# A sum over eight states taken in two f32r halves, its followers one unit later, and trims of set-up and last chain

## The chip, the cores and the metric

The kernel runs on one core of one Trainium2 chip. The metric is the device time of one execution in microseconds (us); of several runs the median is given. The engines are TensorE (PE in the rows, its weight loads PEld), VectorE (DVE), ScalarE (ACT), GpSimd (POOL) and the DMA queue of SyncE (SP). Each engine takes its own instructions strictly in order and waits on semaphores for the others.

## The reference

Eight batch items of 256 tokens by 128 features pass one after the other through four stages. Cut to the formulas, and in one line each:

```python
# 1 conditional experts: 8 gated + 1 shared, weights (128, 512), (128, 512), (512, 128)
y = sum_e coef[b, e] * (silu(h @ Wg[e]) * (h @ Wu[e])) @ Wd[e]
# 2 retention, 16 heads of 8, decay gamma_h, causal
ret = ((Q @ K.T / sqrt(8)) * gamma_h ** (t - s)) @ V          # s <= t
x2 = x + (layernorm(ret) * silu(y @ Wgate + bg)) @ Wo + bo
# 3 masked softmax pooling over the tokens, scores from tanh(x2 @ W1 + b1) @ v
p = softmax(where(mask, scores, -1e30)) @ x2
# 4 attention of 16 heads over the 8 items of a token, layernorm, router, one of 8 experts, layernorm
out = transformer_block(p)
```

## The kernel before

Everything lies transposed, features on the partitions. **The first stage** is cut into 18 units for each item (9 experts, two halves of 512 hidden columns each). For unit n TensorE computes a gate block (`pg`) and an up block (`pu`), ScalarE takes silu of the gate (L796), VectorE multiplies by coefficient and up (`hidden`, L989), and the product is split in two f32r numbers: `h_hi` (a copy in f32r, mostly ScalarE, L729) and `h_lo` (the rest, VectorE, L974). Three units later TensorE takes the down block into `acc`. Each block is six matmuls (two column blocks, each high by high, low by high, high by low; L304 to L306), which keeps float precision with f32r operands. Item 0 (`batch(0, first=True)`) also splits the weights, and its first `PLAIN` units take the down block in plain float with no `h_lo`. Items 1 to 7 run in a loop, `Fori(1, B)`.

**The second and third stage of item b-1, "the chain"**, are laid between the units of item b by hand: `chain(n, ...)` on every engine says what is issued in unit n, and `batch` where in the unit it stands. The last item's chain (`batch(B, last=True)`) runs alone, with filler matmuls (`fill`, `keep_busy`) on TensorE. Retention is computed as a scan: for each of the 8 dimensions of a head, V is spread over the partitions by a selecting matmul, multiplied by K (`outer`, `kv`), scanned with the decay (`scan`, L1016, two states an instruction, four instructions m = 0 to 3 in units 4 to 7) and multiplied by Q (`query_states` on GpSimd, L508). TensorE then sums the eight products (`gather_out`, L1505) with a selecting matrix `gather_w`, whose entries also subtract the mean (L1505, 8 plain float matmuls, two rows of the trace each). In unit 8 this stands between the gate and the up block (`states_out`). What comes out, the centred retention in `r1`, is released by `cen_ready`.

**Behind that sum** stand: `cenT` and its square `sqT` on ScalarE (L760, L761, unit 8, ahead of that unit's silu), the variance matmul on TensorE (L1539, end of unit 8), the reciprocal root by Newton steps on VectorE (`rstd_begin`, `rstd_end`, unit 9, with `hidden` of unit 9 between the two, and then `diag`, L1052), its broadcast on TensorE (L1544, unit 11, the "middle" part of `chain`), the two steps of `gated_norm` on VectorE (L1034, L1035), and the output projection in unit 12 (L1548). GpSimd also multiplies `gammaT` by `cenT` (`scale_norm`, L515), computes the masks of stage 3 (`mask_of`) and the early scores of stage 4 (`early_scores`, longer from item to item).

The fourth stage ("the tail") begins when the last chain is done. The semaphore waits that the prediction speaks of are in the code below: `qs_done`, `cen_ready`, `rstd_step`, `kvqg_ready`, `scaled_done`.

## Time and profile before

| what | value |
|---|---|
| median of 3 runs | 615.71 us (612.36 to 616.46) |
| profiled execution, its own time | 612.51 us |
| its span, first to last instruction | 610.7 us |
| item 0 (0 to 54.5 us) | 54.5 us |
| an item of the loop (161.3 to 214.5 us) | 53.2 us |
| chain of the last item (430 to 475 us) | 45.0 us |
| tail (475 to 610.7 us) | 135.7 us |

How to read it: a row of the timeline gives the start in us from the span's start, how long it took, engine, line, operation, what it writes and reads, how many like it follow at once, and in brackets how long the engine had been idle and who released it. Matmuls are pipelined: each shows some 0.28 us, while starts lie 0.12 us apart, so starts are what to compare. A row that groups by line takes all instructions of one line and shape: busy time, mean of one, idle time before them and who ended it.

### The profile page before, as it was taken

The page shows a single profiled execution, that of the slowest core. Times are in us where ns is not written, and L with a number is a line of the kernel's source. Part 1 is how long each engine was busy: PE and PEld are TensorE (multiplying, and loading weights), DVE is VectorE, ACT ScalarE, POOL GpSimd, SP SyncE. Part 2 cuts the span into 40 slices and gives each one's busy share as a digit, 9 for nine tenths or more (in the row PEclk, how much of TensorE's full clock was granted, in tenths as well). Part 3 has the DMA queues.
Part 4 walks back from the last instruction along what each step waited for, and adds up shares of the span by engine and source line. Part 5 has one row for each costly group of instructions (what it writes and reads, how often), then busy time and mean ns, then how long its engine had stood idle before and what let it go on. Part 6 is the DMA issues. An engine that isn't in the chain of part 4 may idle for free.

```text
span 610.7 us, 11041 instructions
## 1 busy us (share of the span) xinstructions
PE 559.8 (92%) x3866; PEld 496.7 (81%) x3866; DVE 487.6 (80%) x906; ACT 284.7 (47%) x527; POOL 269.6 (44%) x237
## 2 busy tenths in 40 slices
PE   8987999999999999999999998989769788999993
PEld 8887989989998998999899888979645666666762
DVE  3698977788898878879887888888666999877475
ACT  6674546536554653654455354536212025533441
POOL 2754214042323605253462527263682756859122
PEclk9999999999999999999999999999996899988998
DMA  8910000100100110110012011102570000000001
GB/s 305 341 53 2 1 2 19 43 1 26 52 0 0 34 60 0 43 69 0 0 52 77 0 52 43 43 0 60 183 283 1 0 2 0 1 0 2 1 19 52
DMA packets 17433, 29.29 MB, mean 48 GB/s; under 512 B 1394, under 2 KB 11898, under 8 KB 17410
## 3 DMA queue, kind: packets, MB, share of 16 engines
q1 hardware_dynamic: 17410, 29.00, 13.5%
q8 instruction: 12, 0.20, 0.1%
q14 instruction: 11, 0.09, 0.0%
HBM read 23.36 MB, written 5.64 MB: 47 GB/s over the span
## 4 chain that ended last, share of the span: by engine, by line
PE 55%; DVE 26%; issue 10%; POOL 5%; ACT 2%; DMA 1%; DVEq 1%; SPq 0%; ACTq 0%; POOLq 0%
PE pu L304 4%; PE pu L306 4%; PE pu L305 4%; DVE state L1016 4%; PE pg L304 4%; DVE h_lo L974 4%; POOL state L508 4%; PE acc L304 4%; PE pg L306 4%; PE pg L305 4%; PE acc L305 3%; PE acc L306 3%; PE r L1711 2%; DVE kv L1024 2%; DVE ring_dve L384 2%
## 5 line engine op out<-in xcount | busy, mean ns | idle before, releaser
L989 DVE SCALAR_TENSOR_TENSOR hidden<-hidden,coef,pu 128x512 f32<-128x512 f32 x144 | 106.1, 740 | 58.2 <-PE pu L306 31.4
L796 ACT ACTIVATE hidden<-pg 128x512 f32<-128x512 f32 x144 | 85.2, 597 | 113.1 <-PE pg L306 104.3
L974 DVE TENSOR_TENSOR h_lo<-hidden,h_hi 128x512 fp32r<-128x512 f32 x136 | 126.3, 930 | 0.9
L508 POOL TENSOR_TENSOR state<-state,qT 128x512 f32<-128x512 f32 x31 | 43.2, 1393 | 140.8 <-DVE state L1016 140.8
L729 ACT ACTIVATE h_hi<-hidden 128x512 fp32r<-128x512 f32 x122 | 76.5, 627 | 43.2 <-DVE hidden L989 43.2
L304 PE MATMUL acc<-h_hi,w_hi 128*128 128x256 f32 x272 | 80.2, 295 | 7.3 <-DVE h_lo L974 7.2
L304 PE MATMUL pg<-x_hi,w_hi 128*128 (+1 forms) x270 | 81.2, 301 | 0.0
L304 PE MATMUL pu<-x_hi,w_hi 128*128 (+1 forms) x270 | 77.9, 288 | 0.5 <-DVE hidden L989 0.5
L305 PE MATMUL acc<-h_lo,w_hi 128*128 128x256 f32 x272 | 76.9, 283 | 0.0
L306 PE MATMUL acc<-h_hi,w_lo 128*128 128x256 f32 x272 | 76.8, 283 | 0.0
L305 PE MATMUL pu<-x_lo,w_hi 128*128 (+1 forms) x270 | 76.3, 283 | 0.0
L306 PE MATMUL pu<-x_hi,w_lo 128*128 (+1 forms) x270 | 76.3, 283 | 0.0
L306 PE MATMUL pg<-x_hi,w_lo 128*128 (+1 forms) x270 | 76.3, 282 | 0.0
L305 PE MATMUL pg<-x_lo,w_hi 128*128 (+1 forms) x270 | 76.2, 282 | 0.0
L304 PEld LDWEIGHTS acc<-h_hi,w_hi 128*128 128x128 f32 x272 | 52.1, 191 | 8.9 <-DVE h_lo L974 8.5
L304 PEld LDWEIGHTS pg<-x_hi,w_hi 128*128 128x128 f32 x270 | 51.3, 190 | 5.5 <-issue 5.2
L304 PEld LDWEIGHTS pu<-x_hi,w_hi 128*128 128x128 f32 x270 | 51.7, 191 | 1.1 <-DVE hidden L989 0.9
L305 PEld LDWEIGHTS acc<-h_lo,w_hi 128*128 128x128 f32 x272 | 52.1, 192 | 0.4
L306 PEld LDWEIGHTS acc<-h_hi,w_lo 128*128 128x128 f32 x272 | 52.1, 191 | 0.0
L305 PEld LDWEIGHTS pu<-x_lo,w_hi 128*128 128x128 f32 x270 | 51.7, 192 | 0.2
L306 PEld LDWEIGHTS pu<-x_hi,w_lo 128*128 128x128 f32 x270 | 51.7, 192 | 0.0
L305 PEld LDWEIGHTS pg<-x_lo,w_hi 128*128 128x128 f32 x270 | 51.4, 190 | 0.3
(249 smaller groups left out, 1290.1 us busy)
## 6 DMA issues: line engine op xcount, KB each, us to landing
qkvp_scratch<-stage SPq DMA_DIRECT2D x7, 512.0 KB, 2.6
att<-qkvp_scratch SPq DMA_DIRECT2D x2, 1792.0 KB, 11.8
w_raw_third<-experts SPq DMA_DIRECT2D x2, 768.0 KB, 6.5
w_raw_fourth<-experts SPq DMA_DIRECT2D x2, 768.0 KB, 6.6
w_raw<-experts SPq DMA_DIRECT2D x2, 768.0 KB, 6.6
kq<-qkvp_scratch SPq DMA_DIRECT2D x2, 768.0 KB, 5.0
kq<-qkvp_scratch SPq DMA_DIRECT2D x2, 640.0 KB, 4.2
x_sb<-xT SPq DMA_DIRECT2D x9, 128.0 KB, 2.6
```

The lines of the kernel that those rows point to most:

```text
L304: pe.matmul(dst, l_hi, m_hi, start=start, stop=False)
L305: pe.matmul(dst, l_hi, m_lo, start=False, stop=False)
L306: return pe.matmul(dst, l_lo, m_hi, start=False, stop=stop)
L384: eng.tensor_tensor(slot.rearrange("p (s h d) -> p s h d", h=H, d=DH), att3(j)[:, :, 2 * P:3 * P].rearrange("p s (h d) -> p s h d", d=DH), ...
L508: nc.gpsimd.tensor_tensor(s, s, qT[:, :].unsqueeze(1).broadcast_to((P, 2, T)), ALU.mult).then_inc(qs_done, 1)
L729: nc.scalar.activation(h_hi[:, s:s + 2 * T], hidden[:, s:s + 2 * T], ACT.Copy).then_inc(hi_done, 1)
L796: nc.scalar.activation(hidden[:, s:s + 2 * T], pg[n % 2][:, :], ACT.Silu).then_inc(silu_done, 1)
L974: vec.tensor_tensor(h_lo[:, s:s + 2 * T], hidden[:, s:s + 2 * T], h_hi[:, s:s + 2 * T].bitcast(F32), ALU.subtract).then_inc(lo_done, 1)
L989: vec.scalar_tensor_tensor(out=hidden[:, s:s + 2 * T], in0=hidden[:, s:s + 2 * T], scalar=coef[:, bass.ds(b * NE + n // 2, 1)], in1=pu[n % ...
L1016: vec.tensor_tensor_scan(state[:, m * 512:m * 512 + 512], const[:, K_DECAY:K_DECAY + 512], kv[:, s:s + 512], 0.0, ALU.mult, ALU.add).then_ ...
L1024: vec.tensor_tensor(kv[:, s:s + 512].rearrange("p (a t) -> p a t", a=2), src[:, :].rearrange("p (a t) -> p a t", a=2), kT[:, :].unsqueeze( ...
L1711: last = mmul((acc, r0)[g % 2][:, q * P:(q + 1) * P], he[:, at:at + P], w2_sb[:, e * P:(e + 1) * P], start=False, stop=(e == E - 1 and q = ...
```

## The change

For items 1 to 7 the product by Q is split in two f32r halves: after GpSimd's product of state pair m, ScalarE copies it to `qs_hi` (`query_high`, end of units 5 to 8) and GpSimd subtracts to `qs_lo` (`query_low`, one product later). The sum over the states takes both halves by `gather_w`, itself in f32r: 16 f32r matmuls in place of 8 plain ones, the first two pairs at the end of unit 8, the other two between gate and up of unit 9. `cenT`, `sqT`, the variance matmul and the Newton steps stand one unit later than before (9, 9, 10); the broadcast (11) and the projection (12) stay. GpSimd's products now also wait for `qkv_sent`, since `qs_hi` lies over the previous item's `stage`.

Beside that: `PLAIN` is 10, VectorE's set-up of masks and counts in item 0 moves from units 13 to 17 to units 7 to 11, K and V are projected ahead of Q and the gate with a release of their own and with the high part first, and in the last chain `kv` lies in PSUM, `diag` is made by ScalarE, `gammaT` by VectorE directly from `r1`, `w1_lo` ahead of the last early scores, and fillers are moved. The last chain keeps the plain sum.

```diff
-PLAIN = 8
+PLAIN = 10
...
             def query_states(pb, last=False):
                 pool.wait_ge(q_done, pb + 1)
+                if pb >= 1:
+                    pool.wait_ge(qkv_sent, 16 * pb)
                 for m in range(3 if last else 4):
...
                                             ALU.mult).then_inc(qs_done, 1)
+                    if m >= 1 and not last:
+                        query_low(pb, m - 1)
+                if not last:
+                    query_low(pb, 3)
+
+            def query_low(pb, m):
+                pool.wait_ge(qs_hi_done, 4 * pb + m + 1)
+                at = slice(m * 512, m * 512 + 512)
+                nc.gpsimd.tensor_tensor(qs_lo[:, at], state[:, at], qs_hi[:, at].bitcast(F32),
+                                        ALU.subtract).then_inc(qs_lo_done, 1)
...
             query_states(LAST, last=True)
+            pool.wait_ge(w1_hi_done, 1)
+            nc.gpsimd.tensor_tensor(w1_lo[:, :], w1_raw[:, :], w1_hi[:, :].bitcast(F32), ALU.subtract).then_inc(w1_lo_done, 1)
             early_scores(2 * LAST - 2)
-            scale_norm(LAST)
...
+            def query_high(pb, m):
+                act.wait_ge(qs_done, 4 * pb + m + 1)
+                at = slice(m * 512, m * 512 + 512)
+                nc.scalar.activation(qs_hi[:, at], state[:, at], ACT.Copy).then_inc(qs_hi_done, 1)
...
                 if n == 3:
-                    act.wait_ge(kvqg_ready, b)
+                    act.wait_ge(kv_ready, b)
...
-                if n == 8:
+                if n == 9:
                     act.wait_ge(cen_ready, b)
...
+                if n == 9 and last:
+                    g = nw[:, 3 * JT:4 * JT]
+                    act.wait_ge(rstd_step, pb * (RSTEPS + JT) + RSTEPS)
+                    for j in range(JT):
+                        nc.scalar.activation(diag[:, j * P:(j + 1) * P], ident[:, :], ACT.Copy,
+                                             scale=g[:, j:j + 1]).then_inc(rstd_step, 1)
...
-                    ahead = not first and n == 9
+                    ahead = not first and n == 10
...
+                    if 5 <= n <= 8 and not first and not last:
+                        query_high(b - 1, n - 5)
...
-                if n == 13:
+                if n == 7:
                     dve.wait_ge(ld_small, 64)
...
+            def kv_slot(m, last):
+                return pg[m % 2][:, :] if last else kv[:, m % 2 * 2 * T:(m % 2 + 1) * 2 * T]
...
+                        if n == 10 and last:
+                            dve.wait_ge(sq_done, b)
+                            dve.wait_ge(gammaT_done, b)
+                            vec.tensor_tensor(gammaT[:, :], gammaT[:, :], r1[:, 0:T], ALU.mult).then_inc(scaled_done, 1)
-                        if n == 9:
+                        if n == 10:
                             rstd_begin(b, b - 1)
...
-                    if n == 9 and not first:
-                        rstd_end(b - 1)
+                    if n == 10 and not first:
+                        rstd_end(b - 1, last)
...
+                    if plain:
+                        last = mmul(out, sel.bitcast(F32), state[:, at], start=(d == 0), stop=(d == DH - 1))
+                    else:
+                        mmul(out, sel, qs_hi[:, at], start=(d == 0), stop=False)
+                        last = mmul(out, sel, qs_lo[:, at], start=False, stop=(d == DH - 1))
...
                 if n == 2:
+                    fill(pb, 2)
+                    pe.wait_ge(cond_hi, b)
+                    kv_of = ((WK, r0[:, 0:T]), (WV, r0[:, T:2 * T]))
+                    for k, (at, dst) in enumerate(kv_of):
+                        mmul(dst, p_hi[:, at:at + P], c_hi[:, :], start=(k == 0), stop=False)
+                        mmul(dst, p_lo[:, at:at + P], c_hi[:, :], start=False, stop=False)
                     pe.wait_ge(cond_lo, b)
+                    for k, (at, dst) in enumerate(kv_of):
+                        last = mmul(dst, p_hi[:, at:at + P], c_lo[:, :], start=False, stop=(k == 1))
+                    last.then_inc(kv_ready, 1)
...
-                if n == 8:
+                if n == 9:
                     fill(pb, 1)
                     pe.wait_ge(sq_done, b)
...
                 if n == 15:
-                    fill(pb, 5)
+                    fill(pb, 3)
...
-                    if n == 8 and not first:
-                        states_out(b, b - 1)
+                    if n == 9 and not first:
+                        states_out(b, b - 1, 2, 4)
...
+                    if n == 8 and not first:
+                        states_out(b, b - 1, 0, 2)
```

How the instructions of the loop now stand, at three places. First ScalarE, from unit 8's silu to unit 10's, before:

```order
L796 ACTIVATE hidden<-pg 128x512 [waits lo_done]
L729 ACTIVATE h_hi<-hidden 128x512 [waits down_done,h_done]
L760 ACTIVATE cenT<-r 128x256 [waits cen_ready]
L761 ACTIVATE sqT<-r 128x256
L788 REGISTER_ALU
L796 ACTIVATE hidden<-pg 128x512 [waits lo_done,g_ready]
```

The silu at its head is unit 7's and the one at its foot unit 8's. With the change:

```order
L833 ACTIVATE hidden<-pg 128x512 [waits lo_done]
L751 ACTIVATE h_hi<-hidden 128x512 [waits down_done,h_done]
L755 REGISTER_ALU
L757 ACTIVATE qs_hi<-state 128x512 [waits qs_done]
L790 ACTIVATE cenT<-r 128x256 [waits cen_ready]
L791 ACTIVATE sqT<-r 128x256
```

Here the head is unit 8's silu. `cenT` has moved from ahead of unit 8's silu to ahead of unit 9's, and the last `qs_hi` stands right ahead of it.

Second GpSimd, the products of one item, before:

```order
L508 TENSOR_TENSOR state<-state,qT 128x512 [waits state_done] x3
L515 TENSOR_TENSOR gammaT<-cenT,gammaT 128x256 [waits gammaT_done,cen_done]
L558 TENSOR_TENSOR kq<-kq 128x128 [waits ld_kq]
L560 TENSOR_TENSOR kq<-kq 128x2x128 [waits early_step]
L562 TENSOR_TENSOR kq<-kq 128x64x4 [waits early_step]
```

and with the change:

```order
L520 TENSOR_TENSOR state<-state,qT 128x512 [waits state_done,qkv_sent,q_done]
L520 TENSOR_TENSOR state<-state,qT 128x512 [waits state_done]
L531 TENSOR_TENSOR qs_lo<-state,qs_hi 128x512 [waits qs_hi_done]
L520 TENSOR_TENSOR state<-state,qT 128x512 [waits state_done]
L531 TENSOR_TENSOR qs_lo<-state,qs_hi 128x512 [waits qs_hi_done]
L520 TENSOR_TENSOR state<-state,qT 128x512 [waits state_done]
L531 TENSOR_TENSOR qs_lo<-state,qs_hi 128x512 [waits qs_hi_done] x2
L538 TENSOR_TENSOR gammaT<-cenT,gammaT 128x256 [waits gammaT_done,cen_done]
```

Four subtractions now stand between and behind the four products, the last two behind the last product.

Third VectorE, the start of the Newton steps, before:

```order
L989 SCALAR_TENSOR_TENSOR hidden<-hidden,coef,pu 128x512
L974 TENSOR_TENSOR h_lo<-hidden,h_hi 128x512 [waits hi_done] x2
L995 TENSOR_SCALAR nw<-r 128x2 [waits var_ready]
L1011 ISA
L996 TENSOR_SCALAR r<-nw 128x2 [waits rstd_step]
```

and with the change:

```order
L1016 TENSOR_TENSOR h_lo<-hidden,h_hi 128x512 [waits hi_done]
L1028 REGISTER_ALU
L1031 SCALAR_TENSOR_TENSOR hidden<-hidden,coef,pu 128x512 [waits u_ready,silu_done]
L1016 TENSOR_TENSOR h_lo<-hidden,h_hi 128x512 [waits hi_done]
L1037 TENSOR_SCALAR nw<-r 128x2 [waits var_ready]
L1053 ISA
```

Before, the first step follows `h_lo` of unit 8 with `hidden` of unit 9 behind it. Now `hidden` and `h_lo` of unit 9 stand ahead of it, and `h_lo` of unit 8 ahead of those.

## Rows read from the trace of the kernel before

**Rows 1.** Busy time by stage: us, busy and count of each engine, clock, DMA.

```profile
0.00:54.50 54.50, 45.30 (x321) 42.46 (x322) 37.63 (x54) 34.53 (x60) 30.75 (x29) 1.00 0.53 196
...
161.30:214.50 53.20, 52.35 (x400) 49.45 (x400) 44.67 (x76) 27.58 (x53) 19.32 (x22) 1.00 0.08 25
...
430.00:475.00 45.00, 35.06 (x145) 24.13 (x144) 28.30 (x48) 8.14 (x19) 23.47 (x19) 0.89 0.42 158
```

**Rows 2.** Groups by line in the loop, 54.5 to 430 us: busy, mean; idle, releaser.

```profile
L1505 PE MATMUL r<-state,gather_w 128*128 128x256 f32 x112 | 27.2, 385 | 5.6 <-POOL state L508 5.6
...
L1544 PE MATMUL r<-diag,ones 128*128 128x256 f32 x14 | 4.7, 416 | 1.5 <-DVE diag L1052 1.5
```

**Rows 3.** Timeline of TensorE, item 3: gate of unit 8 to broadcast.

```profile
180.38 0.28 PE L304 MATMUL pg<-x_hi,w_hi 128*128 x1
...
181.10 2.75 PE L1505 MATMUL r<-state,gather_w 128*128 128x256 f32 x12
184.66 1.13 PE L1505 MATMUL r<-state,gather_w 128*128 128x256 f32 x4 [0.81 <-POOL state L508]
185.44 0.47 PE L304 MATMUL pu<-x_hi,w_hi 128*128 x1
...
193.35 0.70 PE L1544 MATMUL r<-diag,ones 128*128 128x256 f32 x2
```

**Rows 4.** Timeline of GpSimd: a subtraction, products of item 3, one of the last.

```profile
5.96 1.28 POOL L493 TENSOR_TENSOR w_lo<-w_raw,w_hi 128x512 fp32r<-128x512 f32 x1 [4.99 <-ACT w_hi L710]
...
176.87 1.30 POOL L508 TENSOR_TENSOR state<-state,qT 128x512 f32<-128x512 f32 x1 [2.36 <-DVE state L1016]
180.53 1.65 POOL L508 TENSOR_TENSOR state<-state,qT 128x512 f32<-128x512 f32 x1 [2.36 <-DVE state L1016]
183.34 1.27 POOL L508 TENSOR_TENSOR state<-state,qT 128x512 f32<-128x512 f32 x1 [1.17 <-DVE state L1016]
...
446.45 2.09 POOL L508 TENSOR_TENSOR state<-state,qT 128x512 f32<-128x512 f32 x1 [1.16 <-DVE state L1016]
```

**Rows 5.** Timeline of VectorE, item 3, units 0 to 7.

```profile
163.01 0.68 DVE L974 TENSOR_TENSOR h_lo<-hidden,h_hi 128x512 fp32r<-128x512 f32 x1
...
177.35 1.36 DVE L974 TENSOR_TENSOR h_lo<-hidden,h_hi 128x512 fp32r<-128x512 f32 x1
...
179.24 1.21 DVE L1016 TENSOR_TENSOR_SCAN state<-const,kv 128x512 f32<-128x512 f32 x1
...
181.61 1.65 DVE L1016 TENSOR_TENSOR_SCAN state<-const,kv 128x512 f32<-128x512 f32 x1
```

**Rows 6.** Timeline of ScalarE, item 3, behind the sum.

```profile
185.83 0.38 ACT L760 ACTIVATE cenT<-r 128x256 f32<-128x256 f32 x1 [3.48 <-PE r L1505]
...
186.37 0.61 ACT L796 ACTIVATE hidden<-pg 128x512 f32<-128x512 f32 x1
186.85 0.64 ACT L729 ACTIVATE h_hi<-hidden 128x512 fp32r<-128x512 f32 x1
```

**Rows 7.** Timeline of VectorE, item 3, Newton steps to `diag`.

```profile
189.88 0.14 DVE L995 TENSOR_SCALAR nw<-r 128x2 f32<-128x2 f32 x1
...
191.00 0.75 DVE L989 SCALAR_TENSOR_TENSOR hidden<-hidden,coef,pu 128x512 f32<-128x512 f32 x1 [0.20 <-DVE r L1002]
...
192.82 0.48 DVE L1052 TENSOR_SCALAR diag<-ident,nw 128x128 f32<-128x128 f32 x2
```

**Rows 8.** Groups by line in item 0, TensorE from 42, VectorE from 39.5 to 54.3 us.

```profile
L304 PE MATMUL acc<-h_hi,w_hi 128*128 128x256 f32 x6 | 2.0, 334 | 5.4 <-DVE h_lo L974 5.4
...
L946 DVE CAST itf<-it_bc 128x8 f32<-128x8 int32 x1 | 1.3, 1267 | 0.0
```

**Rows 9.** Timeline of VectorE in the last chain.

```profile
442.08 1.86 DVE L1016 TENSOR_TENSOR_SCAN state<-const,kv 128x512 f32<-128x512 f32 x1
...
454.12 1.27 DVE L1052 TENSOR_SCALAR diag<-ident,nw 128x128 f32<-128x128 f32 x2
...
457.88 0.42 DVE L1034 TENSOR_TENSOR lnT<-gammaT,r 128x256 f32<-128x256 f32 x1 [2.50 <-issue]
```

More of the change, by code:

```diff
@@ L101, in build @@
         kv = sb("kv", 2 * 2 * T)
+        state_at = place["at"]
         state = sb("state", DH * T)
+        place["at"] = state_at
+        qs_lo = sb("qs_lo", DH * T, F32R)
         assert place["at"] <= raw_end
@@ L141, in build @@
         gammaT = sb("gammaT", T)
+        early_at = place["at"]
         cenT = sb("cenT", T)
@@ L757, in chain @@
                                          scale=col[:, C_BETA:C_BETA + 1]).then_inc(betaT_done, 1)
-                if n == 8:
+                if n == 9:
                     act.wait_ge(cen_ready, b)
-                    nc.scalar.activation(cenT[:, :], r1[:, 0:T], ACT.Copy).then_inc(cen_done, 1)
+                    if not last:
+                        nc.scalar.activation(cenT[:, :], r1[:, 0:T], ACT.Copy).then_inc(cen_done, 1)
                     nc.scalar.activation(sqT[:, :], r1[:, 0:T], ACT.Square).then_inc(sq_done, 1)
+                if n == 9 and last:
[4 more added lines that the diff above has]
+                                             scale=g[:, j:j + 1]).then_inc(rstd_step, 1)
                 if n == 10 and last:
@@ L1050, in rstd_end @@
                     newton(st, h, a, c, g_ret, g if k == NEWTON - 1 else g_ret)
-                for j in range(JT):
-                    vec.tensor_scalar(diag[:, j * P:(j + 1) * P], ident[:, :], g[:, j:j + 1], None,
-                                      ALU.mult).then_inc(rstd_step, 1)
+                if not last:
+                    for j in range(JT):
+                        vec.tensor_scalar(diag[:, j * P:(j + 1) * P], ident[:, :], g[:, j:j + 1], None,
+                                          ALU.mult).then_inc(rstd_step, 1)
             def store_qkv(b, pb, j, last):
@@ L1496, in gather_out @@
             def gather_out(pb, m):
+                plain = isinstance(pb, int)
                 fill(pb, (6, 3, 3, 0)[m])
-                if isinstance(pb, int) and m == 3:
+                if plain and m == 3:
                     pe.wait_ge(qs_last, 1)
+                elif plain:
+                    pe.wait_ge(qs_done, 4 * pb + m + 1)
                 else:
-                    pe.wait_ge(qs_done, 4 * pb + m + 1)
+                    pe.wait_ge(qs_lo_done, 4 * pb + m + 1)
                 for a in range(2):
@@ L1504, in gather_out @@
                     d = 2 * m + a
-                    last = mmul(r1[:, 0:T], gather_w[:, d * P:(d + 1) * P], state[:, d * T:(d + 1) * T],
-                                start=(d == 0), stop=(d == DH - 1))
-                return last
-            def states_out(b, pb):
-                pe.wait_ge(betaT_done, b)
-                for m in range(4):
+                    out, sel, at = r1[:, 0:T], gather_w[:, d * P:(d + 1) * P], slice(d * T, (d + 1) * T)
+                    if plain:
[3 more added lines that the diff above has]
+                        last = mmul(out, sel, qs_lo[:, at], start=False, stop=(d == DH - 1))
@@ L1513, in states_out @@
+                return last
+            def states_out(b, pb, first_m, end_m):
+                if first_m == 0:
+                    pe.wait_ge(betaT_done, b)
+                for m in range(first_m, end_m):
                     last = gather_out(pb, m)
-                last.then_inc(cen_ready, 1)
+                if end_m == 4:
+                    last.then_inc(cen_ready, 1)
             def chain(n, b, pb, middle=False):
                 if n == 2:
+                    fill(pb, 2)
[4 more added lines that the diff above has]
+                        mmul(dst, p_lo[:, at:at + P], c_hi[:, :], start=False, stop=False)
@@ L1521, in chain @@
                         last = project(i, dst)
-                    last.then_inc(kvqg_ready, 1)
+                    last.then_inc(qg_ready, 1)
                 if n == 3:
@@ L1604, in batch @@
                         down(b * UNITS, b, UNITS - LAG)
+                    if last and n == 0:
+                        pe.wait_ge(h_done, B * UNITS - 1)
+                        keep_busy(5, pu[0])
                     if n < 2 and not first:
```

66 lines of the change are left out of this document (35 added, 31 removed).

## The prediction, made blind

> **What bounds the kernel now.** First the busy time by stage [rows 1]: in an item of the loop TensorE is busy 52.35 of 53.20 us at full granted clock, while ScalarE and GpSimd are busy half of it or less. So seven of the eight items are bound by TensorE, and a change there counts as far as it takes away work or waits of that engine. The last chain is another thing: TensorE is busy 35 of 45 us, much of it with fillers, so what counts there is the length of the chain through all engines. Then the groups by line inside the loop [rows 2], for what TensorE waits for: the sum over the states (L1505) costs it 5.6 us of waiting for GpSimd in seven items, 0.8 us each, and the broadcast (L1544) 1.5 us, 0.2 us each. The second number is small but says most: TensorE arrives at the broadcast just when VectorE's `diag` is ready. The chain from the sum to the broadcast has no slack. Last the timelines of one item, engine by engine [rows 3 to 7], to walk the change through.
>
> **The sum itself.** From 181.10 to 185.44 us TensorE is at L1505 [rows 3], 4.34 us with 0.81 us of waiting, so 3.53 us of work. The six matmuls of the gate ahead of it take 180.38 to 181.10, 0.12 us each. Sixteen f32r matmuls at that rate are 1.92 us. Work saved: 1.61 us an item; with the wait, 2.42 us, 17 us over seven items. That would be the gain if nothing else moved.
>
> **When the last half is there.** GpSimd's four products become eight instructions; a subtraction of that shape to f32r takes 1.28 us [rows 4], a product 1.27 to 1.30. VectorE and GpSimd get in each other's way. `h_lo` takes 0.68 us alone; the one at 177.35 takes 1.36 and ends at 178.71, 0.54 us after the product of 176.87 ended at 178.17. The scan at 181.61 ends at 183.26, 1.08 us after the product of 180.53; alone it takes 1.21 [rows 4, 5]. In the other direction the product of 446.45 takes 2.09 us, about 0.8 longer, beside a scan. So whoever comes second waits for the whole instruction of the other.
>
> With that, item 3 in this trace's times: the first subtraction waits for the `h_lo` ending at 178.71 and ends near 179.85; the third scan, asked for at 179.24, then ends near 180.95, not 180.45; the third product ends at 182.65; the last scan at 183.75; the second subtraction waits for that scan and ends at 184.9; the last product lets an `h_lo` pass and ends at 186.5, not 184.61; the last copy on ScalarE takes 0.64 us beside the third subtraction, which lets another `h_lo` pass and ends at 188.2; the last one ends at 189.5. TensorE's own order (gate, up and down of unit 8, half the sum, gate of unit 9, 0.72 us each block and 0.96 us each half of the sum) would be through the sum at 185.2. It waits until 189.55 and is through at 190.0, against 185.44 now. Lower bound, if nothing collided: the last product at 184.61, copy 0.64, subtraction 1.28, two states 0.5: 187.05. Earlier is excluded, since the scans ahead are VectorE's and none is removed. Upper bound: each subtraction as long as the longest product row, 2.09, some 1.5 us later than my walk. I take 190.0, since rows show the collisions one by one.
>
> The Trainium skill, "SBUF — State Buffer", section "SBUF: two separate sides", calls the port pair that VectorE and GpSimd share an exclusive lock, held for the whole instruction. By that rule the sum over the parts is the one forecast here; without it, it would be rival A's.
>
> **From the sum to the broadcast.** Now: `cenT` starts at 185.83, 0.39 us after TensorE went on, and `diag` ends at 193.30, 7.5 us later [rows 3, 6, 7]; TensorE fills it with three units' blocks and comes to the broadcast at 193.35. With the change `cenT` stands ahead of unit 9's silu, and unit 9's `h_lo` ahead of the Newton steps, so the chain is: `cenT` to silu 0.54, to `h_hi` 0.48, `h_hi` 0.64, `h_lo` 0.68, `hidden` 0.75, `h_hi` of unit 9 0.64, its `h_lo` 0.68, five steps 1.12 (189.88 to 191.00), `hidden` and the rest 2.30 (191.00 to 193.30): 7.8 us. Nothing in it became shorter, but TensorE's cover did: the broadcast stayed in unit 11, so seven blocks and the variance matmuls, 5.4 us, lie between, where 7.9 us lay. TensorE comes at 195.4 and waits until 190.0 + 0.25 + 7.8 = 198.05, some 2.6 us. Behind it (units 11 to 17, 0 to 3) the order is unchanged and TensorE is busy, so nothing is given back.
>
> Loop: 198.05 against 193.35 is +4.7 us. GpSimd's early scores, now behind the later `gammaT`, fall on the two `h_lo` of that chain; they fall on two `h_lo` now, too, but under cover. I add 0.3: **+5.0 us an item, +35 us** in seven. Bounds: with the sum at 187.05, broadcast at 195.1, +1.75 an item, +12; upper +6.5, +45.
>
> **Item 0.** In its last 12 us TensorE waits 5.4 us for `h_lo` [rows 8], because VectorE does the set-up there, whose small instructions take up to 1.27 us beside GpSimd's masks. Moved to units 7 to 11 they meet GpSimd's weight halves, but VectorE no longer has two `h_lo` there, and TensorE does plain down blocks without waiting. From unit 13 on VectorE has some 2 us of work in TensorE's 2.16 us a unit, so the waits should go. The two plain blocks cost about 0.15 us each. I take **-5 us**; bounds -3 (set-up makes a wait of its own earlier) and -6.
>
> **Last chain.** K and V ahead of Q and gate, high part first: six matmuls and the cover of `c_lo`, -1.2. `kv` in PSUM: the scan at 442.08 takes 1.86 instead of 1.21 [rows 9], two more such collisions follow, 0.65 each: -1.9. `sqT` first: -0.3. `diag` on ScalarE: 1.27 beside GpSimd becomes about 0.65, -0.6. `gammaT` no longer behind GpSimd's early scores: `lnT` starts at 457.88, `diag` ended at 455.39, and the broadcast takes 0.70 [rows 3], so 1.7 us less a semaphore: -1.6. Pooling matmul first and two fillers less: -1.1. Against it: `w1_lo` now waits for ScalarE's weight copy and the early scores come later, beside VectorE's scores: +0.5. Together **-6 us**, bounds -3.5 and -7.5. The tail behind is unchanged.
>
> **Sum.** 612.5 (the profiled execution's own time) + 35 - 5 - 6 = 636.5; I say **637 us**. The median of the runs before is 615.7, half a per cent above that execution; from there the same sum gives 640.
>
> **Rivals.** A: *the new GpSimd work does not collide*. Then the lower bound holds, +12 - 11, 614 us: no change. Against it, every row of an `h_lo` or scan that begins under a product is long by just the rest of that product. Half-way cases give 620 to 626. Chance 0.16.
>
> B, the other side: *TensorE is relieved because the halves are in time*. Place: the last two pairs of the sum, unit 9. It decides at 185.2: if the last `qs_lo` is done by then, TensorE does not wait there, the broadcast comes at 185.4 + 7.8 = 193.2, where it is now, and item 0 and the last chain remain: 612.5 - 1 - 11 = 600 us. If the chain to the broadcast were covered too, seven times 2.42 us come on top: 584. For it: the work saved is real, and units 5 to 8 have room on ScalarE. Against it: the last product alone ends at 184.61. Chance 0.07.
>
> C: *the clock falls in the new waits*. The loop would have waits of about 4 and 2.6 us in each item. Item 0, with its waits of 5.4 us in 12, kept a granted clock of 1.00; the last chain, which waits all through, had 0.89 [rows 1]. At 0.89 in the loop, 51 us of work an item become 57, +44 us: 680. Chance 0.04. The Trainium skill, "TensorE: Matmul & The Clock Gate", section "HAM oscillation — how this bites in real kernels", says that a kernel whose matmuls pause again and again can pay for a throttled clock at each pause; by that rule it would be this rival.
>
> **The numbers.** My forecast has 0.70, its own range 627 to 648; A 0.16, B 0.07, C 0.04; 0.03 is for what I have not seen. The range goes down to A's 612 and up to 648, and leaves out B, C and a part of A. About 1% (some 6 us) is what a measurement of this kernel can tell from no change. Faster by over 1%: B, 0.07, and a little of A: 0.08. Within 1%: most of A, 0.13. Slower: the rest, 0.79.
>
> **What would show it.** In the changed profile the group of the sum should wait for GpSimd's `qs_lo` by 3 to 5 us an item, not 0.8, and the broadcast for `diag` by 2 to 3 us, not 0.2; items should lie 58 us apart, not 53.2, at clock 1.00; the subtractions should show 1.3 to 2.1 us. Item 0 should end near 49.5, with hardly a wait for `h_lo`; the last chain should take 39 us. It would be wrong if the broadcast waited less than 1 us (then VectorE's chain is shorter than I count), or if the last `qs_lo` came within 2 us of the last product.

## The result: slower, 647.1 us against 614.1

The changed kernel takes 647.13 us (median of 4 runs, 645.34 to 650.77), the kernel before, beside it, 614.06: 1.054 times, 95% interval 1.047 to 1.061. The forecast was 637 in a range of 612 to 648, so the median lies just inside.

Where the time went is read from busy time by stage. The boundaries are TensorE's: first gate block of item 1, last matmul on `plT` of item 7 and of the last chain. The same stages before were 53.98, 377.06, 40.67 and 138.99 us. The changed kernel (us of the stage, busy time and count of PE, PEld, DVE, ACT, POOL, granted clock, DMA):

```profile
0.00:50.74 50.74, 46.94 (x312) 44.30 (x313) 34.04 (x52) 33.99 (x59) 27.49 (x26) 1.00 0.59 210
50.74:468.68 417.94, 371.11 (x2789) 350.04 (x2787) 320.69 (x525) 208.48 (x400) 194.82 (x166) 0.97 0.08 25
468.68:506.47 37.79, 29.90 (x133) 20.85 (x131) 25.19 (x43) 8.31 (x19) 21.55 (x16) 0.91 0.50 189
506.47:643.60 137.13, 113.09 (x643) 83.76 (x641) 110.61 (x286) 49.30 (x77) 76.22 (x58) 0.96 0.03 8
```

Item 0 gained 3.2 us, the last chain 2.9, the tail 1.9; the loop lost 40.9. In the loop TensorE's busy time grew by 4 us only, though that of the sum fell from 27.2 to 22.9; the rest is waiting. Groups by line in the loop (busy, mean | idle ahead, who ended it), to be held against [rows 2]:

```profile
L313 PE MATMUL pu<-x_hi,w_hi 128*128 x252 | 73.4, 291 | 7.2 <-DVE hidden L1031 7.2
L1562 PE MATMUL r<-qs_hi,gather_w 128*128 128x256 f32 x56 | 19.0, 356 | 18.6 <-POOL qs_lo L531 18.6
L1611 PE MATMUL r<-diag,ones 128*128 128x256 f32 x14 | 5.4, 472 | 18.4 <-DVE diag L1097 18.4
L531 POOL TENSOR_TENSOR qs_lo<-state,qs_hi 128x512 fp32r<-128x512 f32 x28 | 48.2, 1731 | 0.0
```

The sum waits 18.6 us (5.6 before), the broadcast 18.4 (1.5 before), the up block 7.2. GpSimd is never idle ahead of a subtraction: it is late by its own queue. The timeline of GpSimd in item 3:

```profile
188.11 1.63 POOL L520 TENSOR_TENSOR state<-state,qT 128x512 f32<-128x512 f32 x1 [1.16 <-DVE state L1061]
189.71 2.20 POOL L531 TENSOR_TENSOR qs_lo<-state,qs_hi 128x512 fp32r<-128x512 f32 x1
191.87 1.74 POOL L520 TENSOR_TENSOR state<-state,qT 128x512 f32<-128x512 f32 x1
193.56 2.95 POOL L531 TENSOR_TENSOR qs_lo<-state,qs_hi 128x512 fp32r<-128x512 f32 x2
```

The last product, 1.27 us before [rows 4], begins late behind a subtraction of 2.20 and takes 1.74 itself; two subtractions follow. On TensorE, same item:

```profile
195.33 0.39 PE L1562 MATMUL r<-qs_hi,gather_w 128*128 128x256 f32 x1 [1.91 <-POOL qs_lo L531]
205.30 1.22 PE L1611 MATMUL r<-diag,ones 128*128 128x256 f32 x2 [2.52 <-DVE diag L1097]
206.54 0.42 PE L314 MATMUL acc<-h_lo,w_hi 128*128 128x256 f32 x1
206.75 0.41 PE L315 MATMUL acc<-h_hi,w_lo 128*128 128x256 f32 x1
```

After the wait for `diag` starts lie 0.21 us apart instead of 0.12. The stretch by itself has the lower of the two clock levels:

```profile
205.30:211.00 5.70, 5.70 (x23) 5.36 (x23) 2.19 (x4) 1.42 (x3) 0.00 (x0) 0.50 0.00 0
```

The whole path round an item, worked out from the timelines: start of the first scan, start of the last scan, end of the last product, end of the last subtraction, start of `cenT`, start of the broadcast, first scan of the next item (us, mean over items 1 to 7; the three right-hand columns are experiments told below; a dash where that step is not there):

| stretch | before | changed | trims alone | plain sum later | high half twice |
|---|---|---|---|---|---|
| first to last scan | 9.75 | 10.29 | 9.76 | 9.77 | 9.78 |
| to last product | 2.98 | 4.41 | 2.99 | 2.99 | 3.01 |
| to last subtraction | - | 2.90 | - | - | - |
| to `cenT` | 1.22 | 1.04 | 1.22 | 3.05 | 1.50 |
| to the broadcast | 7.88 | 8.46 | 7.88 | 8.47 | 8.47 |
| to the next first scan | 31.72 | 32.27 | 31.54 | 33.01 | 33.41 |
| sum | 53.56 | 59.37 | 53.39 | 57.28 | 56.16 |

The change costs 5.81 us an item: 4.68 until the sum is done, 0.58 from there to the broadcast, 0.55 behind it.

### The profile page after: what moved, and what is told of

Same layout as the page of the kernel before. It is cut to its first block, busy times and chain, and to the rows that moved or that the text cites. A ratio compares the mean times of both kernels' runs of the same rounds, so it can differ in the third digit from the quotient of the medians.

```text
span 643.6 us, 11149 instructions
## 1 busy us (share of the span) xinstructions
PE 561.0 (87%) x3867; PEld 499.0 (78%) x3867; DVE 490.5 (76%) x903; ACT 300.1 (47%) x555; POOL 320.1 (50%) x264
## 4 chain that ended last, share of the span: by engine, by line
PE 47%; DVE 28%; issue 12%; POOL 9%; ACT 3%; DVEq 1%; ACTq 0%; POOLq 0%
POOL qs_lo L531 4%; DVE state L1061 4%; POOL state L520 4%; PE pu L315 3%; PE pu L313 3%; PE pu L314 3%; PE pg L313 3%; PE pg L315 3%; PE pg L314 3%; PE acc L313 3%; PE acc L314 3%; PE acc L315 2%; DVE h_lo L1016 2%; DVE hidden L1031 2%; DVE atn L1185 2%
## 5 line engine op out<-in xcount | busy, mean ns | idle before, releaser
L520 POOL TENSOR_TENSOR state<-state,qT 128x512 f32<-128x512 f32 x31 | 45.6, 1472 | 119.4 <-DVE state L1061 119.4
L751 ACT ACTIVATE h_hi<-hidden 128x512 fp32r<-128x512 f32 x120 | 75.2, 626 | 51.4 <-DVE hidden L1031 51.3
L314 PE MATMUL pu<-x_lo,w_hi 128*128 (+1 forms) x270 | 77.8, 288 | 0.0
L313 PEld LDWEIGHTS pu<-x_hi,w_hi 128*128 128x128 f32 x270 | 53.3, 198 | 8.6 <-DVE hidden L1031 8.6
L314 PEld LDWEIGHTS pu<-x_lo,w_hi 128*128 128x128 f32 x270 | 53.4, 198 | 0.0
L315 PEld LDWEIGHTS pu<-x_hi,w_lo 128*128 128x128 f32 x270 | 53.2, 197 | 0.0
L315 PEld LDWEIGHTS pg<-x_hi,w_lo 128*128 128x128 f32 x270 | 52.4, 194 | 0.0
```

What stands on the lines that cost most here:

```text
L313: pe.matmul(dst, l_hi, m_hi, start=start, stop=False)
L314: pe.matmul(dst, l_hi, m_lo, start=False, stop=False)
L315: return pe.matmul(dst, l_lo, m_hi, start=False, stop=stop)
L520: nc.gpsimd.tensor_tensor(s, s, qT[:, :].unsqueeze(1).broadcast_to((P, 2, T)), ALU.mult).then_inc(qs_done, 1)
L751: nc.scalar.activation(h_hi[:, s:s + 2 * T], hidden[:, s:s + 2 * T], ACT.Copy).then_inc(hi_done, 1)
```

## Experiments

The expectations took item 0's last gate block for the loop's first. Where they say 420.3 us of loop and 5.5 us gained in item 0, 417.9 and 3.2 are right.

**1. The trims alone.** The sum and its followers as before, in the loop:

```diff
-                    if n == 9 and not first:
-                        states_out(b, b - 1, 2, 4)
+                    if n == 8 and not first:
+                        states_out(b, b - 1, 0, 4)
...
-                        mmul(out, sel, qs_hi[:, at], start=(d == 0), stop=False)
-                        last = mmul(out, sel, qs_lo[:, at], start=False, stop=(d == DH - 1))
+                    last = mmul(out, sel.bitcast(F32), state[:, at], start=(d == 0), stop=(d == DH - 1))
```

> The changed kernel with the sum over the states as it was before in all eight items: plain float, all of it in unit 8, its followers in units 8, 8 and 9, no halves. The trims of item 0 and of the last chain, and K and V ahead of Q and the gate, stay. My theory: the whole loss lies in the loop (from 377.1 to 420.3 us, +43), and comes of the halves and the later followers alone; the rest gave 5.5 us in item 0 and 4.8 behind the loop. So the loop should be back at 377 us, the granted clock at 1.00, and the time at 612.5 - 10 = 602 (600 to 605). Rival: some of the loop's loss comes of what stays (projections in another order, tiles at other addresses). Then the loop stays above 384 us and the time above 609.

Measured: 604.25 us, 0.982 of before (0.975 to 0.989): faster than both kernels. Loop and waits:

```profile
48.73:424.96 376.23, 366.27 (x2789) 346.33 (x2787) 318.06 (x525) 193.56 (x372) 144.53 (x139) 1.00 0.08 27
...
L1548 PE MATMUL r<-state,gather_w 128*128 128x256 f32 x112 | 27.2, 385 | 5.7 <-POOL state L517 5.7
L1596 PE MATMUL r<-diag,ones 128*128 128x256 f32 x14 | 4.7, 416 | 1.5 <-DVE diag L1088 1.5
```

The loop is that of before, wait for wait. So the halves and the later followers cause the whole loss.

**2. Plain sum, but later.** No halves; places of the sum and its followers as changed.

```diff
-                        mmul(out, sel, qs_hi[:, at], start=(d == 0), stop=False)
-                        last = mmul(out, sel, qs_lo[:, at], start=False, stop=(d == DH - 1))
+                    last = mmul(out, sel.bitcast(F32), state[:, at], start=(d == 0), stop=(d == DH - 1))
```

> The changed kernel with no halves: the sum in plain float, but in the new places (two pairs at the end of unit 8, two between gate and up of unit 9), and cenT, the variance and the Newton steps one unit later, the broadcast in unit 11 as before. My theory: the later followers alone cost the cover between sum and broadcast. Counted in the times of item 3 of the kernel before, TensorE is through the sum at 186.8, diag comes at 186.8 + 0.25 + 7.8 = 194.9, TensorE at 192.2, so it waits 2.6 us there; +1.5 us an item, and with the trims 612.5 - 10 + 10.5 = 613 (610 to 618). Rival 1: the places cost nothing and only the subtractions on GpSimd do: 602 and no wait at the broadcast. Rival 2: the granted clock falls whenever TensorE waits that long: 0.97 or less and 618 to 625.

Measured: 630.77 us. The group of the broadcast:

```profile
L1596 PE MATMUL r<-diag,ones 128*128 128x256 f32 x14 | 7.1, 602 | 21.3 <-DVE diag L1088 21.3
```

The wait is there, 3.0 us an item instead of 2.6, and none at the sum. But the loop took 403.3 us, 27 more than with the trims alone, where I had expected 10.5 and rival 2 at most 23: of the 3.9 us an item, 1.84 came until the sum was done (1.36 expected; the up block waits 3.5 us for `hidden` in all), 0.59 up to the broadcast and 1.47 behind it, where six items in seven are longer; the mean of the broadcast's matmuls is 602 ns, 416 at full clock. Rival 2's mechanism held, and its price was higher than it said.

**3. Newton steps back in unit 9.**

```diff
-                        if n == 10:
+                        if n == (10 if last else 9):
                             rstd_begin(b, b - 1)
...
-                    if n == 10 and not first:
+                    if n == (10 if last else 9) and not first:
                         rstd_end(b - 1, last)
```

> The changed kernel with the Newton steps of the loop back in unit 9, ahead of hidden of unit 9 (as in the kernel before they stood behind h_lo of unit 8 and ahead of hidden of unit 9). Halves and places of the sum as changed. My theory: the wait of 2.6 us at the broadcast comes of VectorE doing hidden and h_lo of unit 9 ahead of the steps. diag should come some 6.0 us behind the sum instead of 8, TensorE waits 0.5 to 1 us there, 1.5 to 2 us an item are won: 645.5 - 12 = 633 (629 to 637), a little less if the clock comes back too. The wait for the last qs_lo stays. Rival: the wait at the broadcast moves to the up block or to h_lo (TensorE then waits there for VectorE), and the time stays above 640.

Measured: 628.74 us.

```profile
L1562 PE MATMUL r<-qs_hi,gather_w 128*128 128x256 f32 x56 | 19.0, 356 | 19.2 <-POOL qs_lo L531 19.1
L1611 PE MATMUL r<-diag,ones 128*128 128x256 f32 x14 | 5.3, 460 | 2.7 <-DVE diag L1097 2.7
```

The broadcast's wait fell from 18.4 to 2.7 us and the sum's stayed: two separate causes. `cenT` to broadcast fell from 8.46 to 6.28 us in the mean. The gain, 18 us, is larger than expected: this stretch gave 15, and the one behind the broadcast (31.89 us) another 2.7.

**4. The high half twice, no subtraction.**

```diff
-                    if m >= 1 and not last:
-                        query_low(pb, m - 1)
-                if not last:
-                    query_low(pb, 3)
...
-                        last = mmul(out, sel, qs_lo[:, at], start=False, stop=(d == DH - 1))
+                        last = mmul(out, sel, qs_hi[:, at], start=False, stop=(d == DH - 1))
```

> The changed kernel without the subtraction on GpSimd: the sum takes the high half twice (the low half of the products is left out), so that TensorE has the same 16 matmuls an item and ScalarE the same copies. My theory: the last half is late through the four subtractions on GpSimd, in order behind one another and shut out by VectorE's instructions. Without them the last copy is there at about 185.3 in the times of item 3 of the kernel before, TensorE is through the sum at 185.8 to 186.3 instead of 190.0, and only the wait of 2.6 us at the broadcast is left: 645.5 - 28 = 617, and 610 to 620 with what the clock gives back. Rival: the copies on ScalarE, or the falling clock, are what costs; then 635 or more.

Measured: 623.76 us. The sum no longer waits, scans and products are those of before (table), and `cenT` comes 4.35 us earlier an item. Of these 30 us the loop kept 22:

```profile
L1607 PE MATMUL r<-diag,ones 128*128 128x256 f32 x14 | 7.0, 591 | 21.3 <-DVE diag L1093 21.3
```

The broadcast's matmuls now take 591 ns in the mean, 472 in the changed kernel, so more of them run at the lower clock, and the stretch behind it is 1.14 us an item longer than there, 8 us in all. So the subtractions make the sum late, and the clock took a quarter of the gain.

**5. Fillers in the two waits.** The fillers in `r1` overwrite `betaT`, the bias of the norm, so the right bias is missing from this kernel's results.

```diff
+                    if m == 2:
+                        keep_busy(6, r0)
                     pe.wait_ge(qs_lo_done, 4 * pb + m + 1)
...
+                    if not isinstance(pb, int):
+                        keep_busy(8, r1)
                     pe.wait_ge(rstd_step, b * (RSTEPS + JT))
```

> The changed kernel with fillers on TensorE in the loop's two waits: 6 matmuls of 512 columns ahead of the wait for the third half of the sum (into r0, 1.3 us in a wait of 1.9), and 8 ahead of the broadcast (into r1, 1.8 us in a wait of 2.5). My theory: of the 43 us that the loop lost, 12 or more are matmuls at half the granted clock behind these two waits. With the fillers the granted clock of the loop should be 0.99 to 1.00 instead of 0.97, and the time 645.5 - 12 = 633 (629 to 637). Rival: the clock falls for another reason, or what it costs lies beside the waits anyway; then the clock stays at 0.97 or the time above 641.

Measured: 643.47 us.

```profile
49.78:463.63 413.85, 385.16 (x2887) 358.54 (x2885) 320.40 (x525) 208.43 (x400) 195.25 (x167) 1.00 0.07 25
```

The clock rose to 1.00 as expected, but the loop gained 4.1 us, not 12. I had turned the mean clock of 0.97 into time for the whole loop; a slow matmul costs only where no wait follows that takes it up. The trace of the changed kernel shows it: behind the broadcast the clock was lower in items 3 and 5 alone. In items 1, 4, 6 and 7 it was lower in the sum or right behind it, ahead of the wait for `diag`. Items 1 and 6 of the changed kernel:

```profile
78.40:81.70 3.30, 3.20 (x13) 2.91 (x14) 0.00 (x0) 0.72 (x3) 1.53 (x3) 0.50 0.00 0
378.80:382.10 3.30, 3.30 (x17) 3.30 (x17) 1.68 (x2) 1.58 (x4) 2.84 (x3) 0.50 0.00 0
```

There `cenT` came at most 0.48 us later, and the stretch behind the broadcast was no longer than before (32.03 and 33.26 us against 32.12 and 33.55). With the fillers one such stretch was left in the loop, behind the broadcast of item 5:

```profile
322.40:325.70 3.30, 3.30 (x18) 3.30 (x17) 2.19 (x4) 0.67 (x2) 0.00 (x0) 0.50 0.00 0
```

From there to the next first scan item 5 still took 33.96 us (31.73 before). The lower clock is thus worth some 4 to 6 us of the changed kernel's 41, an estimate from the 4.1 us given back and the 2.2 that item 5 kept; the rest are the waits.

**6. Plain sum later with the Newton steps back.** Experiments 2 and 3 together.

> The plain sum in the new places (two pairs at the end of unit 8, two between gate and up of unit 9) with cenT and the variance in unit 9, but the Newton steps back in unit 9 as well: both waits of TensorE addressed, no halves. My theory: TensorE is through the sum at 186.8 in the times of item 3 of the kernel before and does not wait for the last product; diag comes 6.0 us behind, 0.5 us after TensorE; an item takes 0.5 us less than before and the clock stays at 1.00: loop 373 us, time 600 (596 to 604). Rival: the later places cost by themselves (up block or hidden late, some 0.5 us an item as in the run with the plain sum later): 605 to 612.

Measured: 607.19 us, loop 377.9: the rival. The sum does not wait, the broadcast 3.9 us in all, but the up block 4.0 us for VectorE's `hidden`: with two pairs of the sum no longer ahead of it in unit 8 it comes up before VectorE is done, so moving the sum only moved the wait.

**7. Halves for the first two pairs.**

```diff
-                    if m >= 1 and not last:
+                    if m in (1, 2) and not last:
                         query_low(pb, m - 1)
-                if not last:
-                    query_low(pb, 3)
```

> As the run with plain sum and Newton steps back in unit 9, but the first two pairs of states, and they alone, in halves: two copies on ScalarE and two subtractions on GpSimd an item, both ahead of the last product; the last two pairs in plain float. My theory: the halves that are in time save 0.8 us of TensorE's work an item and nothing waits for them, so the loop comes to 368 us and the time to 594 (589 to 600). Rival: the two subtractions push the scans and with them the last product back by a microsecond or more (as the walk of the prediction has it, 0.5 to 1.9 us); then TensorE waits for the last product instead and the time is 600 to 608.

Measured: 609.50 us, 1.5 above the rival's range, and its mechanism held by half. First to last scan takes 10.29 us and the last product 4.41 from there, as in the changed kernel: in both, these two subtractions are the ones that stand ahead of the last product. But TensorE does not wait for that product. It waits for the second subtraction, and more for VectorE's `hidden`, which stands behind a delayed scan:

```profile
L313 PE MATMUL pu<-x_hi,w_hi 128*128 x252 | 73.6, 292 | 7.8 <-DVE hidden L1029 7.6
L1561 PE MATMUL r<-qs_hi,gather_w 128*128 128x256 f32 x28 | 8.0, 308 | 3.2 <-POOL qs_lo L529 3.2
```

The first of these waits was 4.0 us in experiment 6.

**8. The subtractions on VectorE**, two each at the end of units 7 and 8, Newton steps in unit 9.

```diff
+                    if n in (7, 8) and not first and not last:
+                        query_low(b - 1, 2 * (n - 7))
+                        query_low(b - 1, 2 * (n - 7) + 1)
```

> The run with the Newton steps back in unit 9 (628.7 us), with the four subtractions on VectorE instead of GpSimd: two at the end of unit 7 and two at the end of unit 8. My theory: the last half is late because GpSimd has eight instructions in a row, each shut out by one of VectorE's; on VectorE the last subtraction is there about 1.5 us after the last product (copy 0.64, subtraction 0.68). The wait for the halves falls from 2.7 us an item to 1 or less, the broadcast waits as little as there, the clock comes back: 628.7 - 14 - 6 = 609 (603 to 615). Rival: VectorE has no room for four more instructions there, hidden and h_lo come late and TensorE waits for them instead: 620 or more.

Measured: 621.51 us, in the rival's range but not by its mechanism: the up block waits less for `hidden` than in experiment 3 (4.0 us, there 7.6). The wait at the sum did not fall:

```profile
L1561 PE MATMUL r<-qs_hi,gather_w 128*128 128x256 f32 x56 | 18.2, 350 | 19.0 <-DVE qs_lo L1101 18.9
```

The last product is on time again (2.99 us behind the last scan). But TensorE now waits 2.46 us for the first subtraction, which stands on VectorE behind the last scan, `hidden` and an `h_lo` of 1.34 us. GpSimd's queue is one way to be late; VectorE has no room there either.

**9. The set-up of item 0 back in units 13 to 17**, `PLAIN` 10, on the trims alone.

```diff
-                if n == 7:
+                if n == 13:
                     dve.wait_ge(ld_small, 64)
...
-                if n in (9, 10):
+                if n in (15, 16):
```

> The run with the trims alone, with VectorE's set-up of item 0 back in units 13 to 17 (PLAIN stays 10). My theory: the 5.5 us of item 0 come of the set-up's place, since its small instructions beside GpSimd's masks delay h_lo. So item 1 begins at 52 to 54 us again instead of 48.7, with 3 us or more of waits for h_lo, and the time is 607 to 609. Rival: the two more plain units do it, and item 1 begins before 50 us.

Measured: 610.62 us; item 1 begins at 54.81 us, and the waits of [rows 8] are back:

```profile
48.35 0.38 PE L313 MATMUL acc<-h_hi,w_hi 128*128 128x256 f32 x1 [1.31 <-DVE h_lo L1007]
53.39 0.55 PE L313 MATMUL acc<-h_hi,w_hi 128*128 128x256 f32 x1 [2.63 <-DVE h_lo L1007]
```

The place of the set-up is the gain of item 0. In the twelve profiled executions with the early set-up, the changed kernel among them, item 1 began at 48.7 to 50.8 us. That spread goes with the clock at the start, as the spacing of the matmuls shows it. In seven of them TensorE's starts first lie 0.12 us apart, instead of 0.21, at 4.1 to 5.9 us, and item 1 begins at 48.7 to 49.8; in the other five at 9.5 to 10.3 us, and item 1 begins at 50.4 to 50.8. The same two matmuls in the changed kernel, one of the five, and in the trims alone, one of the seven:

```profile
9.12 0.41 PE L313 MATMUL pg<-x_hi,w_hi 128*128 128x256 f32 x1
9.34 0.41 PE L314 MATMUL pg<-x_lo,w_hi 128*128 128x256 f32 x1
...
7.56 0.28 PE L313 MATMUL pg<-x_hi,w_hi 128*128 128x256 f32 x1
7.68 0.28 PE L314 MATMUL pg<-x_lo,w_hi 128*128 128x256 f32 x1
```

The granted clock of 1.00 in the rows of the stage does not show this. The kernel before reached 0.12 us at 4.3.

**10. Up block ahead of the last pair**, on the trims alone.

```diff
-                        states_out(b, b - 1, 0, 4)
+                        states_out(b, b - 1, 0, 4 if last else 3)
+                    if n == 9 and not first:
+                        variance(b, b - 1)
                     if not last:
                         gate_or_up(b, n, first, 1)
+                    if n == 8 and not first and not last:
+                        states_out(b, b - 1, 3, 4)
...
+                    if n == 11 and not first and not last:
+                        chain(n, b, b - 1, middle=True)
```

> The run with the trims alone, and in the loop three places of TensorE moved: the last pair of the sum behind the up block of unit 8 instead of ahead of it, the variance between gate and up of unit 9, the broadcast behind the down block of unit 11. My theory: what holds the chain is the last product on GpSimd, so the up block (0.72 us) fills the 0.87 us that TensorE waits for it, the chain to diag stays where it is, and the broadcast has 0.72 us more cover by its new place: 0.7 us an item, 604.3 - 5 = 599 (597 to 602). Rival: the projection of unit 12, one block behind the broadcast instead of two and more, then waits for VectorE's norm, or hidden of unit 8 comes in the way of h_lo and the Newton steps; the wait only moves and the time stays at 604.

Measured: 603.07 us. First scan of item 1 to that of the last chain took 371.0 us instead of 373.7: half the gain. The chain to `diag` stayed; the rest came back as in the rival, in these two groups (their waits were 0.5 and 0.3 us with the trims alone):

```profile
L313 PE MATMUL pu<-x_hi,w_hi 128*128 x252 | 74.0, 294 | 2.0 <-DVE hidden L1022 1.9
L1605 PE MATMUL r<-x2T,projw 128*32 128x256 f32 x14 | 4.3, 391 | 2.2 <-DVE x2T L1137 2.2
```

**11. Early scores ahead of `w1_lo`** in the last chain, on the trims alone.

```diff
-            pool.wait_ge(w1_hi_done, 1)
-            nc.gpsimd.tensor_tensor(w1_lo[:, :], w1_raw[:, :], w1_hi[:, :].bitcast(F32), ALU.subtract).then_inc(w1_lo_done, 1)
             early_scores(2 * LAST - 2)
+            pool.wait_ge(w1_hi_done, 1)
+            nc.gpsimd.tensor_tensor(w1_lo[:, :], w1_raw[:, :], w1_hi[:, :].bitcast(F32), ALU.subtract).then_inc(w1_lo_done, 1)
```

> The run with the trims alone, with the early scores of the last chain ahead of w1_lo on GpSimd, as in the kernel before; gammaT stays on VectorE. In the changed kernel GpSimd is idle for 8.3 us in front of w1_lo, and its early scores then lie beside VectorE's scores, which take 2.63 and 2.35 us instead of 1.72 and 0.95. My theory: that is what took 2.4 us of the last chain's gain back; with the early scores in the idle time the chain from x2T to the last qkv falls by 2 us: 602 (601 to 604). Rival: the early scores then shut out gammaT and lnT on VectorE, up to 2.1 us each, and the last chain is as long or longer: 604 to 607.

Measured: 604.25 us. The last chain fell from 37.9 to 35.5 us, a little more than expected (the expectation of experiment 12 has 35.9), but the tail was 3.5 us longer at a lower clock (0.89), so the time shows nothing. VectorE's second score takes 0.95 us again; the first, now beside `w1_lo`, takes 2.75. Timelines of VectorE, then of GpSimd beside it:

```profile
442.93 0.42 DVE L1214 TENSOR_TENSOR gammaT<-gammaT,r 128x256 f32<-128x256 f32 x1 [1.95 <-ACT sqT L784]
...
442.72 2.10 POOL L576 TENSOR_TENSOR kq<-kq 128x896 f32<-128x896 f32 x1
```

`gammaT`, which reads `r` in PSUM, takes 0.42 us in the middle of an instruction of 2.10: the rival's shutting out does not happen.

**12. Experiments 10 and 11 together.**

> The trims, the three moved places of TensorE in the loop and the early scores ahead of w1_lo, together. Their traces gave 2.7 us in the loop (first scan of item 1 to first scan of the last chain, 371.0 instead of 373.7) and 2.0 us in the last chain (35.9 instead of 37.9 us), but each stood beside something longer: item 0 by 1.7 us in the one, the tail by 3.4 us at a granted clock of 0.89 instead of 0.93 in the other. My theory: item 0 and the tail differ like that from one execution to the next whatever the kernel, so both gains stay: 604.3 - 4.7 = 600 (598 to 602). Rival: the longer tail belongs to the early scores' place; then the tail shows 141 us at about 0.89 again and the time is 602 to 604.

Measured: 600.39 us, 0.975 of before (0.970 to 0.980), the best of all.

```profile
0.00:48.99 48.99, 44.89 (x313) 42.20 (x313) 33.97 (x52) 34.03 (x59) 27.39 (x26) 1.00 0.60 218
48.99:422.66 373.67, 366.89 (x2789) 347.92 (x2787) 316.90 (x525) 192.77 (x372) 145.04 (x138) 1.00 0.08 28
422.66:457.97 35.31, 29.30 (x132) 20.28 (x131) 22.98 (x43) 8.32 (x19) 21.55 (x16) 0.95 0.54 202
457.97:599.50 141.53, 118.52 (x643) 88.65 (x641) 110.68 (x286) 49.45 (x77) 76.29 (x58) 0.90 0.03 8
```

Loop and last chain keep both gains. The tail is 141.5 us, with experiment 11's 141.4 the longest of 14 profiled executions (the others 137.1 to 140.2). The rival may hold there; two executions do not settle it.

## Why the prediction came out as it did

The kernel became slower for the cause given, and the time lies in the range, near its upper edge; the sum was 8.9 us low against the profiled execution (645.4 against 636.5). Point by point:

- **When the last half is there: held, to 0.2 us.** The walk gave +0.5 us to the last scan, +1.9 to the end of the last product, +2.9 to 3.0 from there to the last half. Measured: 0.54, 1.97 and 2.90. Through the sum the walk gave 4.56 us an item, the trace 4.68. The agreement is no luck: with the first scans of item 3 laid over each other, 7.04 us apart, seven of the eight ends that the walk gives lie within 0.07 us of the trace's (the eighth, of the third subtraction, has no row of its own). Experiment 4 shows that the subtractions are the cause. The shared lock that the Trainium skill describes ("SBUF — State Buffer", "SBUF: two separate sides") for VectorE instructions with two inputs in SBUF agrees with these lengths, 1.63 to 2.20 us instead of 1.27, and with experiment 11, where an instruction with one input in PSUM was not held up (0.42 us).
- **The wait at the sum: smaller than said**, 2.7 us an item; the walk has 4.8 (190.0 against 185.2). TensorE itself came later, by 1.0 us of waiting for `hidden` at the up block, which the walk had not seen; half of that wait is there without subtractions, too (3.5 us in experiment 2). And idle time leaves out some 0.26 us at each stop: the matmul ahead is shown 0.28 us long where starts lie 0.12 apart, and the one at the stop is followed after 0.22. In item 3 the four stops (1.04 at the up block, 0.46, 1.91 and 0.48 in the sum) so make 4.9 us. The end of the sum is the same.
- **From the sum to the broadcast: mechanism held, size a little low.** The wait is 2.63 us, as said (2.6). The stretch grew by 0.58 us, where I had 0.44. Experiment 3 shows that it is VectorE's order that causes it.
- **"TensorE is busy, so nothing is given back", at clock 1.00: this step failed.** Behind the broadcast the items lost another 3.9 us in sum. Items 3 and 5 took 34.26 and 34.02 us there, 31.74 and 31.73 before, and both ran matmuls 0.21 us apart there. I had given the falling clock 0.04 and priced it at 44 us, all or nothing; it came in part, and experiment 5 got 4.1 us of it back. The loop came to +40.9 instead of +35, within its bounds. The Trainium skill says that a kernel whose matmuls pause again and again can pay for a throttled clock at each pause ("TensorE: Matmul & The Clock Gate", "HAM oscillation — how this bites in real kernels"). These rows agree in kind, with a granted clock of 0.50 behind two pauses; in experiments 2 and 4 the stretch behind the broadcast was longer in six items of seven.
- **Item 0: mechanism held, size smaller in this execution:** -3.2 us instead of -5; other executions gave up to -5.3. Experiment 9 confirms the set-up, and 1 to 2 us of the difference (50.74 against 48.7 to 49.8 us) go with the later rise of the clock in this execution, not with the change.
- **Last chain: -2.9 us instead of -6, outside its bounds.** Between first scan and `x2T` it gained 5.1 us (19.93 to 14.86), where the terms gave 4.4. The front gained 0.2, not 1.2: the last `h_lo` ends 3.2 us behind item 7's last matmul, 2.3 before. And behind `x2T` it lost 2.4 us where I had a gain of 0.6: the +0.5 against it was the term far too small. VectorE's scores lie beside GpSimd's `w1_lo` and early scores there:

```profile
492.94 2.63 DVE L373 TENSOR_TENSOR ring_dve<-att 128x896 f32<-128x896 f32 x1
497.87 2.35 DVE L373 TENSOR_TENSOR ring_dve<-att 128x768 f32<-128x768 f32 x1
```

They took 1.72 and 0.95 us before. Experiment 11 won 2.4 us back by moving the early scores into GpSimd's idle time.

- **The tail: -1.9 us where I had nothing.** Its clock was 0.96 instead of 0.92. Over all profiled executions it was shortest, 137.1 us, at 0.96 and longest, 141.5, at 0.90.

The loop's 5.9 us too many, item 0's 1.8 and the last chain's 3.1 too few, less the tail's 1.9, are the 8.9.

## What to carry to other kernels

Before work is moved behind a chain, walk the chain through every engine's queue to the next place where the bounding engine takes its result up: halving the sum's work here only exposed GpSimd's queue, and moving the followers but not the broadcast took 2.5 us of cover away. Where VectorE and GpSimd work on the same stretch, count each VectorE instruction with both inputs in SBUF as a delay of GpSimd and the other way round; those with an operand in PSUM passed here. And when a wait of some microseconds appears on TensorE, price the clock behind it item by item, as a part of the forecast and not as an all-or-nothing rival.

## Not expected of the hardware

- **The clock does not follow one wait alone.** In the changed kernel waits for `diag` of 2.51 and 2.60 us (items 2 and 4) left TensorE at full clock behind them and the one of 2.52 us (item 3) did not; in experiment 2 items 1 to 3 all waited 2.52 us, and behind that the first two took 1.4 and 1.6 us longer than with the trims alone, the third no longer.
- **A lower clock is cheap where the engine would wait anyway:** raising the loop from 0.97 to 1.00 gave 4.1 us of 417.9, 1.0%.
- **A VectorE instruction with one operand in PSUM passes beside GpSimd:** 0.42 us beside one of 2.10, and the scans of the last chain, with `kv` in PSUM, 1.21 each instead of up to 1.86 [rows 9]. In the changed kernel, one of them and the GpSimd product beside it, which is not held up either:

```profile
479.53 1.21 DVE L1061 TENSOR_TENSOR_SCAN state<-const,pg 128x512 f32<-128x512 f32 x1
...
479.06 1.29 POOL L520 TENSOR_TENSOR state<-state,qT 128x512 f32<-128x512 f32 x1 [5.01 <-DVE state L1061]
```
